# Four heads of a group at a time in three pipelined attentions

### What is the reference?

```python
# layer 0, causal, with a 3x3 convolution over the scores
attn = jnp.einsum('bhqd,bhkd->bhqk', q, k) * scale
attn0 = jnp.where(mask, 0.0, attn)
attn = conv(attn0, kernels)          # 3x3, one kernel for each head and sequence
attn = jnp.where(mask, -jnp.inf, attn)
p = softmax(attn, axis=-1)           # 512 x 512
out = jnp.einsum('bhqk,bhkd->bhqd', p, v)

# layers 2 and 3, against 77 rows of context
scores = jnp.einsum('bhnd,bhmd->bhnm', q, k) * scale
ctx = jnp.einsum('bhnm,bhmd->bhnd', softmax(scores), v)
```

### What was edited?

Scores and weighted values are issued for all four heads of a group together: three rounds for each group in the causal attention, one in the others, into PSUM banks 2 to 5. A round of scores waits for all exponentials of the round before. In the causal attention the exponentials of the first two rounds still cover two heads at a time, those of the third cover four; the buffer of weights `pt` has one place for each head and key range, where two pairs of heads alternated over two places; GpSimd clears four heads at a time. Some other work of TensorE, ScalarE and VectorE moves to other places in the loop. In the later attentions the values of a group stand behind the next group's scores.

```diff
-            pt = carve(2, 2, 1280); junk = carve(2, T)
+            pt = carve(4, 1280); junk = carve(2, T)
...
+            exps_after = lambda n: 5 * (n // 3) + (2, 4, 5)[n % 3]
...
                     def scores(G, rd):
-                        n = 6 * G + rd
+                        n = 3 * G + rd
...
-                        if n >= 2:
-                            pe.wait_ge(c["exp"], n - 1)
-                        for kt, o in ROUNDS[rd % 3]:
-                            for i in range(2):
-                                r = rd // 3 * 2 + i
+                        if n:
+                            pe.wait_ge(c["exp"], exps_after(n - 1))
+                        for kt, o in ROUNDS[rd]:
+                            for r in range(4):
                                 rows = slice(32 * r, 32 * r + 32)
-                                mm = nc.tensor.matmul(ps[:, 2 + n % 2 * 2 + i, o:o + T - P * kt], kc[rows, G % 3, P * kt:P * kt + P],
+                                mm = nc.tensor.matmul(ps[:, 2 + r, o:o + T - P * kt], kc[rows, G % 3, P * kt:P * kt + P],
...
                         scores(G, 0)
                         top(2)
                         if G:
-                            weighted(6 * G - 1)
-
+                            weighted(3 * G - 1)
                         top(3)
-                        scores(G, 1)
-                        top(4)
                         if G + 2 <= last:
                             keys(G + 2)
+                        top(4)
                         top(5)
-                        weighted(6 * G)
+
+                        scores(G, 1)
...
+                        weighted(3 * G)
...
+                        scores(G, 2)
...
+                        weighted(3 * G + 1)
...
                     def exps(G, rd):
-                        n = 6 * G + rd
+                        n = 3 * G + rd
                         act.wait_ge(c["s"], n + 1)
-                        if n >= 6:
-                            act.wait_ge(c["pv"], 3 * (n // 3 - 2) + 3)
-                        o, w = ((0, 512), (512, 512), (1024, 256))[rd % 3]
-                        nc.scalar.activation(pt[:, n // 3 % 2, :, o:o + w], ps[:, 2 + n % 2 * 2:4 + n % 2 * 2, 0:w], ACT.Exp, scale=SCALE)\
-                            .then_inc(c["exp"], 1)
+                        if G:
+                            act.wait_ge(c["pv"], n - 2)
+                        o, w, heads = ((0, 512, 2), (512, 512, 2), (1024, 256, 4))[rd]
+                        for r in range(0, 4, heads):
+                            nc.scalar.activation(pt[:, r:r + heads, o:o + w], ps[:, 2 + r:2 + r + heads, 0:w], ACT.Exp, scale=SCALE)\
+                                .then_inc(c["exp"], 1)
...
                         if G + 1 <= last:
-                            maxima(G + 1, 6, 12)
+                            maxima(G + 1, 6, 9)
+                        if G:
+                            outputs(G - 1)
+                        if G + 1 <= last:
+                            maxima(G + 1, 9, 12)
                             maximum_out(G + 1)
...
-                def scores(G, rd):
-                    n = 2 * G + rd
-                    if rd == 0:
-                        pe.wait_ge(free7_dve, emptied(place["mz", G])[1])
-                    if n >= 2:
-                        pe.wait_ge(c["exp"], n - 1)
-                    for j in range(2):
-                        r = 2 * rd + j
+                def scores(G):
+                    pe.wait_ge(free7_dve, emptied(place["mz", G])[1])
+                    if G:
+                        pe.wait_ge(c["exp"], 2 * G)
+                    for r in range(4):
...
-                    scores(G, 0)
+                    scores(G)
                     top(1)
...
                     if G:
-                        weighted(2 * G - 1)
+                        weighted(G - 1)
                         top(2)
                         outputs_turned(G - 1)
...
-                    scores(G, 1)
...
-                    weighted(2 * G)
                     top(3)
```

More of the change, by code:

```diff
@@ L1285, in select @@
                     def select(n):
-                        pool.wait_ge(c["exp"], n + 1)
+                        pool.wait_ge(c["exp"], exps_after(n))
                         for kt, _ in ROUNDS[n % 3]:
                             w = min(T - P * kt, P + 2)
-                            v = pt[:, n // 3 % 2, :, COL[kt]:COL[kt] + w]
+                            v = pt[:, :, COL[kt]:COL[kt] + w]
                             ins = nc.gpsimd.affine_select(out=v, in_=v, compare_op=ALU.is_ge, fill=0.0, base=-2,
-                                                          pattern=[[0, 2], [1, w]], channel_multiplier=-1)
+                                                          pattern=[[0, 4], [1, w]], channel_multiplier=-1)
                         ins.then_inc(c["sel"], 1)
@@ L1305, in _ @@
                         to_experts = lambda t: scatter(pool, 0, G // 4 - 2, rows0, twins0, t, t + 1) if G % 4 == 3 and G >= 11 else None
-                        for rd in range(3):
-                            select(6 * G + rd)
+                        select(3 * G)
                         to_experts(0)
-                        if G % 4 == 2 and G // 4 + 2 < B:
+                        if G % 4 == 1 and G // 4 + 2 < B:
                             rstd0(G // 4 + 2)
                             near_weights(G // 4 + 2)
-                        select(6 * G + 3)
+                        select(3 * G + 1)
                         to_experts(1)
@@ L1315, in _ @@
                             R_.rstd_of(pool, ch, G // 4 - 1)
-                        select(6 * G + 4)
-                        to_experts(2)
                         if nb < B:
                             products(nb, nt)
-                        select(6 * G + 5)
+                        to_experts(2)
+                        select(3 * G + 2)
                         to_experts(3)
@@ L1401, in weighted @@
                     def weighted(n):
-                        G, rd = n // 6, n % 6
+                        G, rd = n // 3, n % 3
                         pe.wait_ge(c["sel"], n + 1)
@@ L1405, in weighted @@
                             pe.wait_ge(c["pvout"], G)
-                        for kt, _ in ROUNDS[rd % 3]:
-                            for i in range(2):
-                                r = rd // 3 * 2 + i
+                        for kt, _ in ROUNDS[rd]:
+                            for r in range(4):
                                 mm = nc.tensor.matmul(ps[32 * r:32 * r + HD + 1, 6, P * kt:T], v9[:, G // 4 % 3, kt, 4 * (G % 4) + r, :],
-                                                      pt[:, n // 3 % 2, i, COL[kt]:COL[kt] + T - P * kt], start=kt == 0, stop=kt == 2)
+                                                      pt[:, r, COL[kt]:COL[kt] + T - P * kt], start=kt == 0, stop=kt == 2)
                         mm.then_inc(c["pv"], 1)
@@ L1469, in _ @@
                         top(6)
-                        scores(G, 2)
-                        top(7)
                         if nb < B:
                             shifted(nb, nt, 0)
+                        top(7)
+                        weighted(3 * G)
                         top(8)
[L1475 to L1479, removed]
                         if G:
                             outputs_turned(G - 1)
-                        top(11)
-                        weighted(6 * G + 2)
+                        top(9)
+                        scores(G, 2)
                         if nb < B:
                             shifted(nb, nt, 1)
-                        scores(G, 4)
+                        top(10)
+                        weighted(3 * G + 1)
+                        top(11)
                         if nb < B:
                             shifted(nb, nt, 2)
-                        weighted(6 * G + 3)
                         if G % 4 == 1 and G >= 5:
@@ L1500, in _ @@
                             R_.places(pe, take, G // 4 - 2)
-                        scores(G, 5)
-                        weighted(6 * G + 4)
                         if G + 1 <= last:
                             maximum_rows(G + 1)
-                    weighted(6 * last + 5)
+                    weighted(3 * last + 2)
                     outputs_turned(last)
@@ L1562, in exps @@
                     def exps(G, rd):
-                        n = 6 * G + rd
+                        n = 3 * G + rd
                         act.wait_ge(c["s"], n + 1)
-                        if n >= 6:
-                            act.wait_ge(c["pv"], 3 * (n // 3 - 2) + 3)
-                        o, w = ((0, 512), (512, 512), (1024, 256))[rd % 3]
-                        nc.scalar.activation(pt[:, n // 3 % 2, :, o:o + w], ps[:, 2 + n % 2 * 2:4 + n % 2 * 2, 0:w], ACT.Exp, scale=SCALE)\
-                            .then_inc(c["exp"], 1)
+                        if G:
[4 more added lines that the diff above has]
```

(59 more changed lines are left out.)

### What does the profiler show before the change?

How to read it: one execution, slowest core, us unless ns; L and a number is a source line. 1 busy time by engine, 2 the same in 40 slices (tenths; PEclk the granted TensorE clock), 3 DMA queues, 4 the chain that set the end, 5 groups by cost and what they waited for, 6 DMA issues and landing times. The chain is left out here.

```text
span 1796.6 us, 26122 instructions
## 1 busy us (share of the span) xinstructions
PE 1290.6 (72%) x9324; PEld 773.9 (43%) x9324; DVE 1040.1 (58%) x2987; ACT 534.9 (30%) x1061; POOL 598.8 (33%) x744
## 2 busy tenths in 40 slices
PE   1378898998866893566454499789866988987820
PEld 0333344443434893465454388323325953332210
DVE  2455565565642344799999466435334435457797
ACT  0123343333322551222131133124313522323310
POOL 7032322224133253111032444101244531155675
PEclk9988997899987996555555599869857998867665
DMA  4900000000004121643351121310001220022232
GB/s 127 338 1 1 1 1 0 1 1 13 1 12 131 45 72 49 155 111 102 82 140 30 40 60 56 122 39 1 13 24 47 72 66 12 0 71 67 80 99 82
DMA packets 74246, 106.20 MB, mean 59 GB/s; under 512 B 11501, under 2 KB 55712, under 8 KB 71616
## 3 DMA queue, kind: packets, MB, share of 16 engines
q1 hardware_dynamic: 59968, 72.16, 14.3%
q0 software_dynamic: 14144, 32.32, 5.9%
HBM read 77.10 MB, written 27.33 MB: 58 GB/s over the span
## 5 line engine op out<-in xcount | busy, mean ns | idle before, releaser
L833 POOL DMA_INDIRECT y_d<-arena,goal x138 | 132.4, 960 | 185.8 <-DVE arena L916 112.0
L2032 POOL DMA_INDIRECT wide<-in_w_ud,arena x128 | 130.5, 1020 | 82.0 <-DVE arena L2063 45.1
L1701 DVE CUSTOM_DVE_ANT_0 arena<-ps,far 128x512 f32<-128x512 f32 (+3 forms) x256 | 117.8, 488 | 59.6 <-PE ps L1375 59.0
L2959 PE MATMUL ps<-wide,arena 78*128 78x32 bf16 x3840 | 110.1, 187 | 49.9 <-ACT wide L3072 41.5
L1290 POOL TENSOR_SCALAR_AFFINE_SELECT arena<-arena 128x260 f32<-128x260 f32 (+1 forms) x128 | 53.1, 427 | 255.8 <-ACT arena L1568 255.8
L2959 PEld LDWEIGHTS ps<-wide,arena 78*128 78x128 bf16 x3840 | 109.3, 104 | 56.2 <-ACT wide L3072 45.4
L1012 PEld LDWEIGHTS ps<-arena 128*128 128x128 f32 (+1 forms) x1012 | 123.2, 191 | 4.1
L1012 PE MATMUL ps<-arena 128*128 128x128 f32 (+1 forms) x1012 | 123.6, 274 | 0.0
L1568 ACT ACTIVATE arena<-ps 128x1024 f32<-128x1024 f32 (+1 forms) x96 | 84.6, 882 | 106.8 <-PE ps L1397 106.6
L1397 PE MATMUL ps<-arena 32*128 32x128 f32 (+3 forms) x512 | 112.2, 486 | 1.1 <-DVE arena L1720 1.1
L2583 DVE TENSOR_REDUCE arena<-ps 128x6 f32<-128x462 f32 (+1 forms) x96 | 55.2, 582 | 84.0 <-PE ps L2323 76.8
(11 more groups left out here) (514 smaller groups left out, 2637.7 us busy)
## 6 DMA issues: line engine op xcount, KB each, us to landing
arena<-low_d SPq DMA_DIRECT2D x32, 780.0 KB
xs_d<-zrow SPq DMA_DIRECT2D x1, 10320.0 KB, 35.6
arena<-xs_d SPq DMA_DIRECT2D x69, 129.0 KB, 2.1
arena<-y_d SPq DMA_DIRECT2D x16, 256.0 KB, 3.2
arena<-in_w SPq DMA_DIRECT2D x2, 1408.0 KB
y_d<-arena,goal POOLq DMA_INDIRECT x138
wide<-in_Wfc SPq DMA_DIRECT2D x1, 2048.0 KB, 11.5
wide<-in_Wproj SPq DMA_DIRECT2D x8, 256.0 KB, 6.2
```

Source lines behind the costliest of these rows:

```text
L833: pool.indirect_dma_start(out=y_d, in_=yb[:, i % 2, c, :], in_offset=None, out_offset=bass.IndirectOffsetOnAxis(ap=goal[:, i % 4, c:c + 1] ...
L1701: ins = nc.vector.tensor_tensor_reduce(junk[:, n % 2, 384 * i:384 * i + w], ps[:, n % 2, 384 * i:384 * i + w], far[:, T - w:T], 1.0, 3 * N ...
L2032: pool.indirect_dma_start(out=rows_g[t % 4][:, h, :], out_offset=None, in_=A["w_ud"], in_offset=bass.IndirectOffsetOnAxis(ap=eidi[:, t % 8 ...
L2959: mm = nc.tensor.matmul(ps[:, 2 * (i % 3) + h // 2, col:col + 4 * HD], ring[m_ % 4][:, h * NK + p_, t % 2 * P:t % 2 * P + P], table[n // 4 ...
```

### How fast was the old version?

| | before |
|---|---|
| median time | 1777.56 us |
| profiled execution, own time | 1798.3 us |
| its span | 1796.6 us |
| TensorE busy | 1290.6 us (72%) |
| VectorE busy | 1040.1 us (58%) |
| GpSimd busy | 598.8 us (33%) |
| ScalarE busy | 534.9 us (30%) |
| mean granted TensorE clock | 0.781 |
| values, then scores of the later attentions (L2356, L2343) in the chain that ended last | 2%, 1% of the span |

### What was predicted before the run?

The prediction took TensorE to bound the first attention (busy 335 of 372 us). Savings of 65 us there and 35 in the later attentions, 100 off 1777.6, gave 1678 us, 8 times in 10 between 1605 and 1752.

### Did it help?

Run time went down by 5.7%.

The kernel takes 1680.7 us, median of 4 runs (1679.27 to 1683.76), against 1782.12 us before (the median of now four runs, the fourth at 1790.23): a ratio of 0.943 (95% interval 0.938 to 0.948), 101 us less. The profiled execution took 1679.27 us with a span of 1677.5 us; before these were 1798.3 and 1796.6, some 16 us above the median before. Mean granted clock: 0.769, before 0.781.

What follows compares the result with a forecast made beforehand.

Steps and rivals of the forecast that it cites:

- Half of the TensorE time of scores and values goes: All attentions: if four heads overlap as two already do, a group's scores and values take half the TensorE time.
- 65 us for the causal attention: First attention: half its scores and values is about 101 us, credited as 65 because VectorE's 220 us is close behind.
- The scores' wait for exponentials: First attention: without the second pair of banks, each round waits for all earlier exponentials; other TensorE work can fill that gap.
- The 0.88 us: First attention: average time of a wide exponential, for which each round of scores would wait.
- 35 us for the two later attentions: Later attentions: half of 108 us is 54, credited as 35 because the last layer's selection and gathers partly set the pace.
- The sum, 100 us: Whole kernel: 65 us from the first attention plus 35 from the later ones, off 1777.6 us.
- The way to the other side: First attention: clock falls to 0.61, TensorE's 235 us becomes 358, waits add 24; kernel near 1825 us; slower by over 1%: 0.09.

### Why was the prediction right, and where its terms were off?

The main cause of the measured 101 us (1782.1 to 1680.7): TensorE's array takes four heads' scores or values in the time of two. Four heads' values over 512 columns took 1.05 us after the change and two heads' 1.03 before; with the pairs forced apart in the later attentions, and hardly anything else taken back, the kernel gave 53 of that part's 56 us back (1734.2 us against 1680.7). With the pairs forced apart in the causal attention it gave back 94 (1774.2 us), more than that part's 46, since the rest of the change there costs time.

**Half of the TensorE time of scores and values goes.** Right. The prediction's premise was an inference from two heads to four, and the trace after bears it out: the records of scores and values, causal and later, went from 379.7 to 185.9 us. A full-array float32 product over 512 columns took 0.94 us and four heads' scores together 1.10, which is 4 x 0.94 / 1.10 = 3.4 times as fast as four such products in turn. The Trainium skill, "TensorE: Matmul & The Clock Gate", section "Measured speedup vs the span model", gives 3.07 times for four products packed by rows at 512 columns; the trace agrees and lies some 11% higher.

**65 us for the causal attention.** Too much: with this part changed alone the kernel took 1736.5 us against 1782.6, 46 us (interval 39 to 57), and the causal stretch shrank by 52. The prediction took half of the 203 us of scores and values, 101, and cut it because TensorE would be left with 235 us and VectorE, with 220, is close behind. The 101 was right for these records, 100 us by the two traces, but not for the engine. Added up by line, all of TensorE's records had 413.3 us before in a stretch in which the engine was busy for 336.6: 77 us ran beside another line's products. After, 313.3 and 265.2: 48 us. So the engine itself won 71 us, not 100, and was left with 265 us. Most of the 29 us between is company lost by the row maxima (L1375 before, L1374 after; 32 rows of the array each), which can run beside the scores next to them in the program. Row maxima and scores that start together, from the timeline before and then after:

```profile
349.13 0.50 PE L1375 MATMUL ps<-fr 32*128 32x512 f32 x1
349.13 1.12 PE L1397 MATMUL ps<-arena 32*128 32x512 f32 x3
...
310.72 0.49 PE L1374 MATMUL ps<-fr 32*128 32x512 f32 x1
310.73 1.35 PE L1395 MATMUL ps<-arena 32*128 32x512 f32 x8
```

Added up over the records of the traces, row maxima ran beside scores for 54.5 us before and 31.0 after. The rest of the 29 is bookkeeping, since the modelled end of a record reaches some 0.07 us into the next. In the program, rounds of scores and row maxima are neighbours at eight places of a group before and, with three rounds for six, mostly at five after, which fits; no run varies this alone. That four heads fill the strips of the array and leave no room is not the reason that the runs point to: with pairs of heads apart, which fill two of four, row maxima ran beside scores for 27.9 us, no more than with four together. Then TensorE's idle time rose from 39 to 58 us, which leaves 71 - 19 = 52. The turned maxima (L1383 before, L1382 after) in that stretch, with the idle time of TensorE in front of them, and its largest waits there after the change:

```profile
L1383 PE MATMUL ps<-ident,arena 128*128 128x128 f32 x60 | 10.3, 296 | 1.4 <-issue 1.4
...
L1382 PE MATMUL ps<-ident,arena 128*128 128x128 f32 x60 | 10.9, 311 | 23.1 <-issue 8.3 <-DVE glog L695 5.0 <-DVE arena L1696 2.5
```

```profile
PE ps L1374 <- DVE arena L1682: 10.2, 9, 1.6
PE ps L1347 <- issue: 10.0, 12, 5.9
PE ps L1382 <- issue: 8.3, 4, 5.6
PE ps L1382 <- DVE glog L695: 5.0, 1, 5.0
```

(The line that waited and what it waited for, us in all, times, longest us.) The scores' wait for exponentials, which the prediction feared for the lost second pair of banks, is 1.6 us of TensorE's idle time in the profile after. (The 0.88 us that it gave a wide exponential is the mean of wide and narrow ones; wide ones alone average 1.02 us after.) So what stood behind TensorE was not VectorE's 221 us of 323.5: TensorE's idle time that VectorE ended fell from 27 to 22 us. It was lost company in the array and new idle time where one group ends and the next begins: before the turned maxima it rose from 1.4 to 23.1 us, and before the queries (L1348 before, L1347 after) from 5.1 to 10.1. Of these 33 us some 18 are "issue", for which the profile shows no cause. With the pairs apart the causal stretch was 37 us longer than before, 26 of it busy and 11 idle, and TensorE's lines overlapped by 46 us instead of 77: that is what the rest of the change costs there, some 13 us for the added waits included. No run separates the moved work, the single set of banks and the lost company further, and the share of each stays open.

**35 us for the two later attentions.** Too little: with these changed alone the kernel took 1727.0 us against 1782.6, 56 us (interval 51 to 62). The prediction read from the chain of waits that the last attention spends some 54 us of the span in scores and values, doubled it to 108 for both, and halved that. This 54 was the right size; the cut to 35, because selection and gathers of the last layer would set the pace, was the step that failed. The last attention's stretch went from 190 us (same code as before, in the run with the causal part alone) to 162, and the other's from 178 to 151: 28 and 27 us, the last layer's side work or not (counted from the first scores to the last values, 31 and 26). The part after the last attention took 91 and 92.5 us. In the last attention VectorE is busy for 116 of 162 us, so it had room. It is the next limit: in the chain that ended last TensorE went from 6% to 3%, VectorE and GpSimd's gathers from 5% and 2% to 6% and 4%.

**The sum, 100 us.** The two errors, 19 us too much and 21 too little, cancelled by luck; the predicted 1678 us and the measured 1680.7 are closer than the terms deserve.

**The way to the other side: lighter work drops the granted clock to 0.61, and the kernel ends near 1825 us.** It did not happen. TensorE's busy share of the causal stretch went from 90% to 82% with the clock at 0.91 for 0.93. In the later attentions it went from 80% to 71% and from 83% to 68%, against the run with only the causal part changed, with 0.81 and 0.75 for 0.82 and 0.71. The stretch that had 0.61 at 59% busy is another stage, the sampled attention, with pauses of TensorE of its own, one of 8.9 us.

### What carries over to other kernels?

Where heads or other small products sit on their own 32 rows or their own 32 columns of the array, issue all four together: look in the timeline whether four take the time of two, and compare the lengths of a pack, not the mean of a record, which hardly changed here. Before halving a group's busy time, add the lines of the engine up and compare with its busy time in the stretch: what already runs beside other work can't be won twice (100 us by the groups were 71 for the engine here). And where a cut in an estimate is only a guess that another engine is near, look at that engine's busy share in that very stretch.

### What did the runs show of the hardware that was not expected?

Packing by rows and by columns are alike: four heads' scores (32 rows each) took 1.10 us and four heads' values (77 rows, 9 columns each) 1.05, against 1.08 and 1.03 for two with the pairs forced apart.

Switching between the two kinds of packing costs little. With scores and values of pairs in turn, starts lay 1.01, 0.96 and 1.02 us apart, each with a change of the packing behind it; three full-array products in a row, with no change between them, took 2.75 us to the next start, 0.92 us each. So a change costs at most some 0.1 us. The Trainium skill, "TensorEngine Tiling (Array Packing)", section "Key Properties", says that a change of the tiling mode drains the engine; no run here shows the drain by itself, and these starts leave it no more than that 0.1 us.

A wait of TensorE for its own earlier product, in the middle of a round, cost about 0.14 us: in the causal attention two heads' values, the wait and two more heads' values took 2.13 us, where two packs of 1.03, each 0.07 into the next, would have 1.99. An estimate had it at 0.2 us.
